# The transfer of the row maxima moves from SyncE's queue to ScalarE's

## The diff under test

ScalarE issues the transfer of the maxima from its own queue directly after its copy, having waited for the copy's completion; SyncE no longer issues it. Source, destination, semaphores and the wait of TensorE stay as they are. The first transfer, ahead of the loop, moves too.

```diff
--- before.py
+++ after.py
@@ -1082,12 +1082,6 @@
 
         @block.sync
         def _(sp):
-            def put_max(w, slot, parity):
-
-                sp.wait_ge(max_rows_ready, w + 1)
-                sp.dma_start(q_op[slot][PROD_ROWS:ROWS, :].rearrange("m (t i) -> m t i", t=TB),
-                             max_rows[parity][:, :]).then_inc(max_in[slot], DMA)
-
             def unit(G, s, first, last, stored, store):
 
                 u = G * SLOTS + s
@@ -1099,8 +1093,6 @@
                         sp.wait_ge(pv_done, TB * u)
                     nxt = G if s < 1 else G + 1
                     res.load_scores(sp, nxt * SLOTS + (s + 3) % SLOTS, (s + 3) % SLOTS)
-                if not (last and s == SLOTS - 1):
-                    put_max(u + 1, (s + 1) % SLOTS, (s + 1) % 2)
                 if s % 2 == 0 and not (last and s >= 1):
                     res.load_values(sp, nxt // GPB, (s + 2) % SLOTS // 2)
                 if store is not None:
@@ -1118,7 +1110,6 @@
             res.load_scores(sp, 2, 2)
             firsts.wait_last(sp)
             ffw.load(sp, a)
-            put_max(0, 0, 0)
             unit(0, 0, True, False, None, None)
             group(0, True, False, None, 0)
             with sp.Fori(1, PAIRS_ALONG) as G:
@@ -1270,6 +1261,12 @@
                 nc.scalar.activation(max_rows[parity][:, :], turn_bank[0:MAX_PARTS * TB, 0:P],
                                      ACT.Copy).then_inc(max_rows_ready, 1)
 
+            def put_rows(w, slot, parity):
+
+                act.wait_ge(max_rows_ready, w + 1)
+                act.dma_start(q_op[slot][PROD_ROWS:ROWS, :].rearrange("m (t i) -> m t i", t=TB),
+                              max_rows[parity][:, :]).then_inc(max_in[slot], DMA)
+
             def group(G, first, last, along):
                 for s in range(SLOTS):
                     u = G * SLOTS + s
@@ -1285,6 +1282,7 @@
                         if t == 5 and not (last and s == SLOTS - 1):
                             sent = s >= 1 or not first
                             take_rows(u + 1, (s + 1) % 2, (s - 1) % SLOTS if sent else None, G if s >= 1 else G - 1)
+                            put_rows(u + 1, (s + 1) % SLOTS, (s + 1) % 2)
                         if t == 0 and before:
                             outs.take_out(act, u - 1, first and s == 1)
                         if t == 7 and before:
@@ -1316,6 +1314,7 @@
                             project.part(act, G, 1)
 
             take_rows(0, 0, None, 0)
+            put_rows(0, 0, 0)
             group(0, True, False, True)
             with act.Fori(1, PAIRS_ALONG) as G:
                 group(G, False, False, True)
```

## What the kernel has to compute

```python
q = _lin(xn, Wq, bq).reshape(b, n, H, HD) / np.sqrt(HD).astype(np.float32)
k = _lin(xn, Wk, bk).reshape(b, n, H, HD)
score = jax.nn.softmax(jnp.einsum('bihd,bjhd->bhij', q, k), axis=-1)
v = _lin(xn, Wv, bv).reshape(b, n, R, HD)
out = jnp.einsum('bhij,bjrd->bihrd', score, v)
qv = _lin(xn, Wqv, bqv).reshape(b, n, H, 1, QK) / np.sqrt(QK).astype(np.float32)
comp = jnp.concatenate([qv, out], axis=-1) @ Ws.T + bs
comp = jax.nn.softmax(comp, axis=3)
out = (comp * out).sum(axis=3).reshape(b, n, DIM)
```

## Where the time went without the edit

| what | value |
| --- | --- |
| median of three runs | 1197.37 us (1195.98 to 1198.86) |
| the profiled execution, its own time | 1196.76 us |
| its span | 1194.7 us |
| TensorE matmuls busy | 1149.7 us, 96% |
| GpSimd busy | 999.9 us, 84% |
| VectorE busy | 953.0 us, 80% |
| ScalarE busy | 753.2 us, 63% |
| mean granted TensorE clock | 0.989 |

### Its profile

How to read it: one execution, slowest core, us unless ns; L and a number is a source line. 1 busy time by engine, 2 the same in 40 slices (tenths; PEclk the granted TensorE clock), 3 DMA queues, 4 the chain that set the end, 5 groups by cost and what they waited for, 6 DMA issues and landing times.

```text
span 1194.7 us, 27276 instructions
## 1 busy us (share of the span) xinstructions
PE 1149.7 (96%) x7773; PEld 538.3 (45%) x7773; DVE 953.0 (80%) x2139; ACT 753.2 (63%) x1461; POOL 999.9 (84%) x626
## 2 busy tenths in 40 slices
PE   4899999999999999999999999999999999997898
PEld 2244444444444444444444444434444444445675
DVE  6876788888888888888888888778888888768762
ACT  4176667667766667676667676656666666664453
POOL 4388999999999999999999999978989899983321
PEclk9699999999999999999999999999999999999999
DMA  5345656666665666565656656655666666550000
GB/s 122 106 91 125 133 126 135 135 131 137 135 129 127 126 134 136 123 142 126 132 123 145 136 122 140 140 118 127 128 125 132 134 131 130 109 100 6 18 26 27
DMA packets 64538, 139.35 MB, mean 117 GB/s; under 512 B 7125, under 2 KB 26037, under 8 KB 64501
## 3 DMA queue, kind: packets, MB, share of 16 engines
q0 software_dynamic: 27712, 100.21, 44.7%
q1 hardware_dynamic: 36006, 38.35, 10.0%
q10 hardware_dynamic: 782, 0.33, 0.1%
HBM read 22.21 MB, written 8.39 MB: 26 GB/s over the span
## 4 chain that ended last, share of the span: by engine, by line
PE 82%; DVE 8%; issue 3%; DMA 2%; DVEq 1%; ACT 0%; POOL 0%; POOLq 0%; ACTq 0%
PE out_bank L1167 33%; PE col_bank L1157 17%; PE row_bank L1138 17%; DVE rowmax L1333 3%; PE den_bank L986 3%; PE down_bank L1607 2%; DVE att_all L374 2%; PE turn_bank L1008 2%; DMA q_op<-max_rows 1%; PE turn_bank L239 1%; DMA quad<-later_quad 1%; PE mid_bank L1627 1%; DVE norm_normed L569 1%; PE ff_turn_bank L523 1%; DVEq L374 1%
## 5 line engine op out<-in xcount | busy, mean ns | idle before, releaser
L1333 DVE TENSOR_REDUCE rowmax<-row_bank 128x1 f32<-128x512 f32 x1024 | 662.5, 685 | 168.8 <-PE row_bank L1138 165.0
L1283 ACT ACTIVATE prob<-col_bank 128x512 f32<-128x512 f32 x1024 | 554.8, 594 | 270.0 <-PE col_bank L1157 269.0
L1167 PE MATMUL out_bank<-prob,v_op 128*64 128x512 f32 x2048 | 536.1, 595 | 0.2 <-ACT prob L1283 0.2
L1445 POOL TENSOR_TENSOR addend<-prob 128x1024 f32<-128x1024 f32 x128 | 333.1, 2603 | 7.2 <-ACT prob L1283 5.9
L1138 PE MATMUL row_bank<-k_op,q_op 72*64 72x512 bf16 x2048 | 327.9, 387 | 7.5 <-DVE rowmax L1333 5.3
L1157 PE MATMUL col_bank<-q_op,k_op 74*64 74x512 bf16 x2048 | 318.2, 383 | 2.8 <-DMA q_op<-max_rows 2.7
L1157 PEld LDWEIGHTS col_bank<-q_op,k_op 74*64 74x64 bf16 x2048 | 116.9, 109 | 251.6 <-ACT prob L1283 193.5
L1138 PEld LDWEIGHTS row_bank<-k_op,q_op 72*64 72x64 bf16 x2048 | 123.9, 109 | 145.6 <-DVE rowmax L1333 59.0
L1445 POOL TENSOR_TENSOR quad<-prob 128x1024 f32<-128x1024 f32 x64 | 156.0, 2438 | 38.3 <-ACT prob L1283 38.1
L1167 PEld LDWEIGHTS out_bank<-prob,v_op 128*64 128x64 f32 x2048 | 154.1, 136 | 66.7 <-issue 9.7
L1445 POOL TENSOR_TENSOR later_quad<-prob 128x1024 f32<-128x1024 f32 x64 | 159.0, 2485 | 28.0 <-ACT prob L1283 27.5
(11 more groups left out here) (214 smaller groups left out, 936.0 us busy)
## 6 DMA issues: line engine op xcount, KB each, us to landing
quad<-addend POOLq DMA_DIRECT2D x64, 512.0 KB, 4.8
later_quad<-addend POOLq DMA_DIRECT2D x64, 512.0 KB, 6.2
quad<-later_quad POOLq DMA_DIRECT2D x62, 512.0 KB, 7.0
k_op<-k_parts SPq DMA_DIRECT2D x63, 144.0 KB
q_op<-q_parts SPq DMA_DIRECT2D x189, 48.0 KB
v_op<-v_all SPq DMA_DIRECT2D x32, 256.0 KB, 2.4
q_parts<-along_parts SPq DMA_DIRECT2D x11, 192.0 KB, 2.2
k_parts<-along_parts SPq DMA_DIRECT2D x33, 64.0 KB, 6.4
```

The costliest lines, as they stand in the source:

```text
L1167: last = nc.tensor.matmul(out_bank[ih * VW:(ih + 1) * VW, :], v_op[slot // 2][:, t, :], outs.halves(prob[:, t, :])[:, :, ih, :], start=(t ...
L1283: nc.scalar.activation(prob[:, t, h * HALF:(h + 1) * HALF], col_bank[h][:, :], ACT.Exp).then_inc(exp_done, 1)
L1333: nc.vector.tensor_reduce(rowmax[:, parity, t, h:h + 1], row_bank[h][:, :], AX.X, ALU.max).then_inc(max_done, 1)
L1445: pool.tensor_tensor(dst, prob[:, 2 * k, :], prob[:, 2 * k + 1, :], ALU.add).then_inc(pair_done, 1)
```

## A guess before measuring

TensorE was taken to set the pace, its matmuls busy 96% of the span. A loss of 5.5 us in first units less 2.7 us given back made about +3 us: 1200.3 us, range 1195.5 to 1206.5.

## On the chip

Slower: a run takes 0.73% more time than it did.

The changed kernel takes 1205.22 us (median of five runs, 1203.72 to 1207.61) against 1196.87 us (five runs of the kernel before beside it): ratio 1.0073, 95% interval 1.0057 to 1.009. It is slower by about 8.4 us. The mean granted clock is 0.989 in both.

The account below looks back on a forecast made before the run.

Parts of the forecast that it names:

- SyncE was always ready, so nothing comes from an earlier issue: At the maxima's transfer SyncE waited for ScalarE's copy 64 times of 64, so ScalarE can't issue earlier: no gain.
- In ordinary units the issue hides behind TensorE's transposes: Tile 6 outside first units: exponentials delayed to 577.12 us still end before TensorE writes their banks from 577.19: no loss.
- 0.5 us lost in each of 11 groups: First unit of groups with a projection: normalization plus issue make tile 6's exponentials late for TensorE, 5.5 us in all.
- At most 2.7 us given back by a queue of its own: TensorE's idle time before matmuls waiting for the maxima: a shorter landing, without operand loads, gains at most 2.7 us.

## Looking back

### Why the prediction was right, and where its sum was too small

The forecast was 1200.3 us (1195.5 to 1206.5), slower, out of three statements: nothing is gained from an earlier issue; in the first unit of each group, where a normalization follows the copy, the issue makes the exponentials late and TensorE stand still; a queue of its own for the maxima gives back at most 2.7 us. The measured time is 1205.22 against 1196.87 us, ratio 1.0073 (1.0057 to 1.009). Direction and place were right. The loss was 8.4 us where about 3 were forecast. The cost in the first units was 8.3 us and not 5.5; what came back was 5.5 us and not 2.7, and for another reason than the forecast gave. These two misses cancel, by luck, and nearly all of the remaining loss, 4.4 us, lies in terms that the forecast did not have.

In what follows a period is the time between the starts of two successive copies of the maxima by ScalarE, in one profiled execution of each kernel. There is one copy in each unit, and a group has four units; the first 11 of the 16 groups carry a projection.

**Main cause.** Waiting for its copy and issuing the transfer hold ScalarE for 0.95 us between its copy and the normalization in the first unit of each of 11 groups; the exponentials of tile 6 come that much later, and TensorE, which has little slack there, loses 0.8 us in ten of these groups and 0.2 in one. The periods behind those copies sum to 185.40 us against 177.12, +8.3 us. With this one transfer of each group put back on SyncE, and the rest left on ScalarE, the kernel took 1198.73 us and the 11 periods 177.36. With all real transfers on SyncE and a second one of 4 KB, which nobody reads, issued by ScalarE, it took 1204.36 us and the periods 186.02.

**SyncE was always ready, so nothing comes from an earlier issue: right.** SyncE began the transfer 0.02 us after the copy, ScalarE begins it 0.03 us after.

**In ordinary units the issue hides behind TensorE's transposes: right.** With ScalarE issuing in three of four units only, each of the other three periods grew by at most 0.35 us in sum over the first 11 groups.

**0.5 us lost in each of 11 groups: the term that was mis-sized.** The forecast took SyncE's row, 0.69 us, as the time for which ScalarE is held. The row of the issue is even shorter on ScalarE, 0.62 us, but the normalization starts 0.97 us behind the copy instead of 0.02. With the wait for the copy alone and no issue, it started 0.28 us later. The reading that fits both is that ScalarE had prepared the normalization while the copy ran, and now starts on it only behind the wait and the issue; the runs show the times and not the preparing itself. Put 0.95 for 0.69 into the same sum, and 0.5 becomes about 0.8: the measured value. The Trainium skill, Perfetto Trace Analysis, section "DMA Instruction — HWDGE (DVE, Sync)", says that the reported window of such an issue starts when its semaphores are satisfied and ends when the sequencer is free for the next instruction, so that fetching, decoding and waiting lie outside it. This trace agrees: the row of 0.62 us begins 0.03 us behind the copy, and the normalization follows 0.32 us behind the row's end.

**At most 2.7 us given back by a queue of its own: wrong in its reason, and half of what came back.** The 2.7 us were two standstills ahead of matmuls in the kernel before, 0.88 and 1.80 us, and the change removed both. The periods from the second unit's copy to the third's in the first 11 groups, which hold the first of them and nine waits of weight loads alone, became 1.9 us shorter together. The nine waits, 7.0 us in all, make only 0.8 of that, so they were mostly hidden, as the forecast had it. The same period in the twelfth group, just behind the end of the loop over the first 11 (the loop change), became 3.6 us shorter, 15.05 against 18.62: there TensorE had stood still for 1.80 us and then run at a granted clock of 0.50. So 5.5 us came back. The queue did not bring them. With ScalarE issuing in the first units only, and these late transfers still on SyncE, the same periods took 174.64 us (176.54 before) and 15.04. With SyncE issuing in the first units only, and these transfers on ScalarE's queue, they took 176.88 and 16.36, and weight loads waited 11.5 us for the maxima, as in the kernel before (11.4). The very first transfer, too, had a queue of its own in the changed kernel, and TensorE waited 1.65 us for it, which it had not done before.

What goes with the gain is when SyncE's stores leave. It loads the next operands only when they have landed. At the loop change of the kernel before, the stores left behind the first unit's copy, and the operand loads were issued until 0.60 us ahead of the next transfer of the maxima; with the change the stores left ahead of that copy, and the loads were out 6.2 us ahead of the transfer. In three profiled kernels SyncE sent both the values and the stores of a group's first unit ahead of the copy (the changed one, the one with only that unit's transfer on ScalarE, and the one with the maxima behind the stores on SyncE); there the period of the loop change was 15.04 or 15.05 us. In the other five it was 15.71 to 18.62. That this order is what avoids the late landing is an inference from those traces; one execution of each was profiled.

**Not seen at all: SyncE runs ahead.** The forecast spoke of SyncE only as losing an instruction. Its wait for the copy had also held back the load of the values. Without it the load leaves 4.75 us ahead of the copy, its median landing goes from 2.4 to 5.4 us, and in four of the last five groups the period from the third unit's copy to the fourth's rises, 65.60 us together against 63.32. The order of values before maxima, alone and with ScalarE as it was, gave 65.71 us for those four and 1201.33 us in all. So the second cost of the change, 2.3 us, is one of order. The Trainium skill, DMA: Bandwidth & Descriptors, section "Issuing engines are not separate DMA queues", says that transfers of all issuing engines share the same 16 DMA engines, and that a second issuer saves only the time of the issue. This case agrees: on ScalarE's queue the maxima kept weight loads waiting for 11.5 us where SyncE's stores left late, and the issue's time was moved to the engine that could spare it least.

The sum over the traces: 8.3 in the first units + 2.3 in the four late periods + 0.7 ahead of the second copy of all - 1.9 from second to third copies and + 1.4 from third to fourth in the first 11 groups - 3.6 at the loop change = 7.2 of 7.3 us. The 1.4 us lie nearly all in the second group (17.66 us against 16.31), and no run shows their cause. Of the stretch ahead of the second copy, 1.65 us are the new wait for the very first transfer. A wait like it, 1.50 us, stands in the one other kernel in which ScalarE sends that transfer, and in none of the rest. But the whole stretch differed from that of the kernel before by -0.3 to +2.2 us over the runs, also where that wait is missing, and this is left unexplained.

### What to carry to other kernels

Count an issue on a computing engine as the whole gap that it opens, its row plus the wait for its own result and the start of the next instruction that no longer overlaps (0.95 us here for a row of 0.62), and compare it with the slack that this engine has there before somebody needs its next result; busy share over the whole span says nothing about it. If a queue engine stands in a wait for most of the time, that wait may also be what times the transfers behind it: before it is taken away, look at what will leave earlier and what that will meet. And before a late small transfer is given a queue of its own, look at which larger transfers leave just ahead of it: here a new queue left it late, while moving them earlier went with its landing in time.

### What the runs showed of the hardware

- A wait of ScalarE for its own copy, with no issue behind it, delayed the next instruction by 0.28 us (0.30 us behind the copy's end instead of 0.02).
- The issue of a transfer of 4 KB has a row of 0.62 to 0.79 us on ScalarE in the changed kernel (median 0.63) and 0.62 to 0.76 on SyncE in the kernel before (median 0.69). With the maxima behind four stores on SyncE's queue, the same issue took 0.82 to 1.17 us in 11 groups, and TensorE's matmuls then waited 0.36 to 1.32 us for its data, although it was issued at most 0.42 us behind the copy's end.
- In the kernel before, after TensorE had stood still for 1.80 us, its granted clock was 0.50 (1.2 GHz) in the stretch from 790 to 792 us; in the stretch in which it stopped, 786 to 788 us, it was still 1.00. In three other kernels, where the wait in this place was 1.1, 1.4 and 1.5 us, the clock stayed at 1.00.
- A transfer on a queue of its own can land as late as on a shared one. With the second unit's maxima issued by ScalarE and SyncE's stores sent behind the first unit's copy, weight loads waited 11.5 us for them in 12 places, against 11.4 us in 11 places with all of them on SyncE.
